# Second attention in fp32 on 32 rows with its input stage one batch at a time

## The chip, the cores and the metric

The kernel runs on one core of a Trainium2 chip. The metric is the device time of one launch in microseconds (us). The kernel before takes 284.78 us, the median of three runs (283.5 to 288.43). Its profiled execution spans 284.9 us from the first to the last instruction; no other time is given for that execution, so 284.9 is used as its own.

The engines are named as the profile names them: PE multiplies matrices and transposes by a product with the identity, DVE and POOL do elementwise work and reductions, ACT does exponentials, squares, roots, Gelu and copies, SP issues the DMAs. Each engine works through its own queue in order, and waits only on semaphores.

## The reference

```python
def cond(x, ...):                      # x: (4, 256, 128), 16 heads of 64
    xn = ln(x, g_norm); q = heads(xn @ Wq); k, v = split(xn @ Wkv)      # one k, v for all heads, one null key
    sim = l2norm(q)*q_scale @ (l2norm(k)*k_scale).T * 8 + bias(MLP of i-j), causal
    return ln(softmax(sim) @ v @ Wout, g_out)
def ffn(x, ...):                       # x: (4, 256, 128), 16 heads of 8
    h = rms(x, n1_w)
    q, k, v = rms(heads(h @ wq.T), qn_w), rms(heads(h @ wk.T), kn_w), heads(h @ wv.T)
    attn = softmax(where(causal, q @ k.T * 8**-0.5, -inf))              # the second attention
    ao = (attn @ v) @ wo.T;  ao[:, :, :32] = 0;  x = x + ao
    xf = rms(x, n2_w); wts = top2(softmax(xf @ gate_w.T))
    moe = sum of four experts (Gelu, SiLU, 4 layers, 3 layers), each times its wts;  moe[:, :, :32] = 0
    return x + moe
out = x + ffn(cond(x))
```

All arithmetic is fp32 in effect; what is bf16 in the kernels is split in parts or exact (identity, mask).

## The kernel before

Four batches (B) of 256 tokens are two tiles (T) of 128 tokens each. The order of all work is written out by hand for each engine; semaphores join them. PSUM is one tensor `banks` of 8 banks of 512 fp32 columns: `sc` (banks 0 to 3) holds scores and later FFN layers, `oa` (4 and 5) weighted values, `tm` (6 and 7, halves `zb` and `mb`) what is left: sums, transposes, projections, y.

*First attention.* For each batch b, `scores(b, c)` (L1239) makes six tiles of 1024 columns by products on 64 rows, `weights` (L546) takes the exponential, `weigh` (L888) multiplies by the bias table, `values` (L1272) and `sums` (L1292) follow, `inverse_sums` sends the inverse sums through DRAM, POOL multiplies (`normalised`, L389), and `out_product` (L1300) gives y. `stats_y` and `scaled_y` (L905 to L919) make x2 of it two batches later. In the last batch (b = 3) DVE also does `group_sums(0)` and `group_scaled(0)` for batches 0 and 1.

*Input of the second attention.* It runs in three groups: batches 0 and 1 together, then 2, then 3 (GROUPS). `turn2` transposes the normed x2 (L1312), `project2` multiplies by wq, wk and wv (L1322), ACT copies and squares (`group_read`, L529 to L532), DVE sums by head, ACT takes the square root (L537, with a table load, and one more to go back to Exp, L538), DVE inverts and scales (L872, L875). Then `split(b)` (L946 to L961) writes q and k as three bf16 parts each, so that six products of parts, 8 wide, fill 48 of 64 rows of a head; `turn_parts` (L1371, 16 bf16 transposes a call) and `operands_out` (L998, L1001) give the operands of two heads on 128 rows.

*Second attention.* `scores2(b, c)` (L1399) makes six tiles of 1024 columns in `sc`, two buffers: bf16 products on 128 rows, 256 columns wide for the first key tile (c = 0, 1, 3, 4) and 128 wide for the second (c = 2, 5). Each tile is ended by bf16 products of the identity with `later_bf` (L1403), which add -1e30 above the diagonal. `chunk2` (L585) takes the exponential, `values2` (L1421) multiplies by v and a column of ones, `evacuate2` (L590) copies, `turn_outputs` (L1433), `weighted_outputs` (L1007, L1009), `turn_back` (L1439), `out_product2` (L1445) and `add_attention` (L1014) end the batch, one batch behind the scores.

*Gate and FFN.* `gate(h)` (L1502, L1506) on PE and `gate_inputs(h)` on DVE give the logits for two batches; each of the two stands between other stages, with PE's queue waiting in it. Then for each batch eight layers (L1516), ACT's Gelu (L629), `silu_expert`, `down(b)` (L1553, 32 products) and `add_experts` (L1117). Gate weights for all tokens (some 20 small DVE operations, L1084 to L1109) follow the second gate.

## Time and profile before

| | |
|---|---|
| median of three runs | 284.78 us (283.5 to 288.43) |
| span of the profiled execution, taken as its own time | 284.9 us |
| PE busy (products / weight loads) | 225.1 us (79%) / 155.4 us (55%) |
| DVE busy | 160.6 us (56%) |
| ACT busy | 128.9 us (45%) |
| POOL busy | 74.2 us (26%) |
| mean granted clock of PE | 0.939 |

Busy shares are over the whole span. No engine is busy throughout, so the stages, and in each the wait that ends last, say more than the shares. A clock of 1.00 is 2.4 GHz, 0.50 is 1.2 GHz; a mean between them is a mix in time.

### The profile page before, as it was taken

What the parts mean: (1) busy time and instruction counts of PE and PEld (TensorE: products, weight loads), DVE (VectorE), ACT (ScalarE), POOL (GpSimd) and SP (SyncE); (2) the same over time, 40 slices, a digit from 0 to 9 for tenths busy, and PEclk for the clock granted to TensorE, in tenths of its full rate; (3) what the DMA queues carried; (4) which work ended last, traced back from release to release, by engine and by line L of the source; (5) the groups of instructions that cost most, each with busy time, mean ns of one, the idle gap of its engine ahead of it and who ended that gap; (6) DMA issues with size and microseconds to landing.
All of it is one profiled execution on the core that took longest, in us unless ns stands there. A gap on an engine that the chain in (4) does not pass through costs nothing.

```text
span 284.9 us, 4858 instructions
## 1 busy us (share of the span) xinstructions
PE 225.1 (79%) x1906; PEld 155.4 (55%) x1906; DVE 160.6 (56%) x335; ACT 128.9 (45%) x175; POOL 74.2 (26%) x77
## 2 busy tenths in 40 slices
PE   0386985798789989968916897698985996999993
PEld 0253544434345546533805584466663896898983
DVE  1988798271843664561494878938515134853313
ACT  0225895863724434420430537956576250424240
POOL 3518599800006054057006121000003003000000
PEclk9999999999999999995985699979999798699999
DMA  7800270000060240330060000000000000000000
GB/s 197 374 1 0 56 244 5 1 2 0 21 147 2 62 107 2 97 68 2 20 145 3 0 0 2 0 2 0 1 2 0 2 0 0 1 21 18 0 18 18
DMA packets 10067, 11.73 MB, mean 41 GB/s; under 512 B 928, under 2 KB 9648, under 8 KB 9792
## 3 DMA queue, kind: packets, MB, share of 16 engines
q1 hardware_dynamic: 10048, 11.47, 14.1%
q8 instruction: 13, 0.21, 0.3%
q14 instruction: 6, 0.05, 0.1%
HBM read 10.38 MB, written 1.09 MB: 40 GB/s over the span
## 4 chain that ended last, share of the span: by engine, by line
PE 55%; DVE 24%; ACT 10%; POOL 4%; issue 3%; DMA 2%; POOLq 0%; DVEq 0%; SPq 0%; ACTq 0%
PE banks L1516 13%; PE banks L1272 8%; PE banks L1239 5%; DVE probs L888 5%; PE banks L1300 4%; PE banks L1421 3%; PE banks L1553 3%; PE banks L1167 3%; PE banks L1371 2%; ACT probs L546 2%; PE banks L1292 2%; DMA rows<-in_rows 2%; PE banks L1399 2%; PE banks L1322 2%; ACT probs L585 2%
## 5 line engine op out<-in xcount | busy, mean ns | idle before, releaser
L888 DVE TENSOR_TENSOR probs<-probs,eb 128x1024 f32<-128x1024 f32 x24 | 29.4, 1242 | 32.1 <-ACT probs L546 32.1
L585 ACT ACTIVATE probs<-banks,shift 128x1024 f32<-128x1024 f32 x24 | 26.5, 1116 | 25.9 <-PE banks L1403 25.9
L1272 PE MATMUL banks<-probs,kvt 128*64 128x512 f32 (+1 forms) x128 | 25.8, 537 | 8.5 <-DVE probs L888 8.3
L546 ACT ACTIVATE probs<-banks,key_shift 128x1024 f32<-128x1024 f32 x24 | 25.9, 1112 | 12.0 <-PE banks L1239 11.6
L1239 PE MATMUL banks<-qt,kT 64*128 64x512 f32 x96 | 25.3, 628 | 2.6 <-ACT probs L546 2.1
L360 POOL TENSOR_TENSOR qin<-qss,minus_half 128x16 f32<-128x16 f32 x8 | 23.1, 2902 | 6.3 <-DVE qss L727 6.2
L1516 PE MATMUL banks<-keys_space,wb 128*128 (+1 forms) x72 | 20.9, 445 | 0.0
L1272 PEld LDWEIGHTS banks<-probs,kvt 128*64 128x64 f32 x128 | 8.4, 147 | 22.7 <-DVE probs L888 12.2
L1371 PE MATMUL banks<-ident_bf,parts 128*128 128x128 bf16 x128 | 10.2, 244 | 10.3 <-DVE parts L961 7.9
L1399 PE MATMUL banks<-qt 128*128 128x128 bf16 (+1 forms) x128 | 16.4, 266 | 1.9 <-ACT probs L585 1.1
L1117 DVE SCALAR_TENSOR_TENSOR x<-banks,ga,x 128x96 f32 (+1 forms) x32 | 10.2, 318 | 12.9 <-PE banks L1553 8.9
L1516 PEld LDWEIGHTS banks<-keys_space,wb 128*128 128x128 f32 x72 | 15.9, 227 | 2.6
L389 POOL TENSOR_TENSOR o_raw<-o_raw,spread 128x2048 f32<-128x2048 f32 x2 | 9.1, 4535 | 30.2 <-DMA spread<-softmax_inverse_sums 30.2
L1167 PE MATMUL banks<-wa,on 128*128 128x512 f32 x32 | 16.0, 622 | 1.2 <-DVE spread L733 1.2
L1371 PEld LDWEIGHTS banks<-ident_bf,parts 128*128 128x128 bf16 x128 | 8.8, 111 | 13.9 <-issue 9.9
L629 ACT ACTIVATE o_raw<-banks 128x512 f32<-128x512 f32 x12 | 7.2, 597 | 19.1 <-PE banks L1516 19.1
L1516 PE MATMUL banks<-o_raw,wb 128*128 128x256 f32 x64 | 15.3, 383 | 0.0
L389 POOL TENSOR_TENSOR on<-on,spread 128x2048 f32<-128x2048 f32 x2 | 9.9, 4932 | 18.9 <-DMA spread<-softmax_inverse_sums 18.9
L1421 PE MATMUL banks<-probs,v2f 128*32 128x256 f32 (+1 forms) x256 | 12.6, 340 | 2.2 <-ACT probs L585 2.2
L1399 PEld LDWEIGHTS banks<-qt 128*128 128x128 bf16 x128 | 10.7, 106 | 5.2 <-ACT probs L585 1.8
L1516 PEld LDWEIGHTS banks<-o_raw,wb 128*128 128x128 f32 x64 | 12.4, 194 | 1.9 <-ACT o_raw L629 0.2
L1239 PEld LDWEIGHTS banks<-qt,kT 64*128 64x128 f32 x96 | 7.8, 185 | 10.3 <-ACT probs L546 6.3
(214 smaller groups left out, 443.4 us busy)
## 6 DMA issues: line engine op xcount, KB each, us to landing
spread<-softmax_inverse_sums SPq DMA_DIRECT2D x16, 256.0 KB, 5.6
eb<-bias_table SPq DMA_DIRECT2D x4, 512.0 KB, 6.0
wb<-in_wb SPq DMA_DIRECT2D x1, 1842.0 KB, 10.8
wa<-in_wa SPq DMA_DIRECT2D x1, 1160.0 KB, 7.3
x<-in_x SPq DMA_DIRECT2D x1, 512.0 KB, 4.3
softmax_inverse_sums<-zin SPq DMA_DIRECT2D x4, 128.0 KB, 1.7
out<-x SPq DMA_DIRECT2D x4, 128.0 KB, 1.8
rows<-in_rows SPq DMA_DIRECT2D x1, 456.0 KB, 5.9
```

Source lines behind the costliest of these rows:

```text
L360: pool.tensor_tensor(out, ss, minus_half[:, 0:ss.shape[1]], ALU.pow).then_inc(s[done], 1)
L389: pool.tensor_tensor(ob[b % 2][:], ob[b % 2][:], spread[:], ALU.mult).then_inc(s["on_ready"], 1)
L546: nc_.activation(pb[c], sc[:, 1024 * (c % 2):1024 * (c % 2 + 1)], ACT.Exp, bias=key_shift[:, b, k:k + 1]).then_inc(s["exp_done"], 1)
L585: nc_.activation(pb[c], sc[:, 1024 * SLOT[c]:1024 * (SLOT[c] + 1)], ACT.Exp, bias=shift2[:, 3:4]).then_inc(s["exp2_done"], 1)
L888: v.tensor_tensor(p, p, w, ALU.mult).then_inc(s["mult_done"], 1)
L1167: last = mm(slot(t)[:, 512 * k:512 * (k + 1)], xb[:, b, P * i:P * (i + 1)], wa[:, A_Q + 512 * k:A_Q + 512 * (k + 1)], start=True, stop=True)
L1239: last = mm(out.rearrange("p (m i) -> p m i", m=rhs.shape[1]), lhs, rhs, start=True, stop=True)
L1272: last = mm(out, vn[:, b, part], rhs, start=(part == 0), stop=(part == 2))
L1371: last = turn(turned_bf[:, at:at + P], by_token[:, t, P * (4 * g + m):P * (4 * g + m + 1)], ident_bf[:])
L1399: mm(sc[:, at + wide * i:at + wide * (i + 1)], lhs, rhs, start=(i % (n // 2) == 0), stop=False, skip_group_check=True)
L1421: last = mm(out, v2f[:, part, 8 * g + 4 * k + r], rhs, start=(k == 0 and part == 0), stop=(part == 1), skip_group_check=True)
L1516: last = mm(sc[:, 512 * (n % 4) + S * o:512 * (n % 4) + S * (o + 1)], wb[:, w + HID * i + P * o:w + HID * i + P * (o + 1)], part, start=(i ...
```

## The change

*Scores.* `scores2(b, c)` makes three tiles of 2048 columns, all of `sc`, one buffer. The operands are fp32 on 32 rows: a row quarter holds four heads of 8. `kz` is k four times, each time with the rows of one head of four (`head_gain` holds the gains of that head and zero elsewhere), so a product of 32 rows gives one head's scores. For i in turn, four such products, one on each row quarter, go to four different banks. Tile 0 holds the second key tile (16 products of 128 columns) and ends with four bf16 mask products of 512 columns; tiles 1 and 2 hold the first key tile (8 products of 256 columns each), and there the zeros above the diagonal come from `causal` on DVE, a product with `keep` after the exponential. The split in bf16 parts, its transposes and its copies are gone.

*Input.* It runs for one batch at a time, in pieces that lie between others: for batch 0 within the last batch of the first attention, for batches 1 to 3 within the second attention of the batch before. The square root and the inverse are now Ln and Exp(-0.5 ...) on ACT, from one table with Exp, and one Newton step on DVE. Values go from PSUM straight into `v2f`, which is now there for all four batches.

*Order.* Outputs are transposed and weighted in two halves. The first gate lies within the second attention of batch 3, the second between FFN layers of batch 1, and gate weights are made for half the tokens at a time. y of batch 3 goes to bank 5.

```diff
-            def scores2(b, c, following=True):      # six tiles of 1024, two buffers
...
-                for i in range(n):
-                    m, e = divmod(8 * g + (4 * k if k < 2 else 0) + i, 2)
...
-                for j in range(2):
-                    bank = halves(sc[:, at + 512 * j:at + 512 * (j + 1)], n // 2)
-                    last = mm(bank[:, :, 0:P], ident_bf[:], later_bf[:, None, :].to_broadcast([P, n // 2, P]), start=False, stop=True,
-                              skip_group_check=True)
+            def scores2(b, c):
+
+                pe.wait_ge(s["operands2_ready"], b + 1)
+                if b or c:
+                    pe.wait_ge(s["exp2_done"], 3 * b + c)
+                else:
+                    pe.wait_ge(s["exp_done"], 6 * B)
+                for i in range(2 if c else R4):
+                    for q in range(R4):
+                        r = slice(32 * q, 32 * (q + 1))
+                        if c:
+                            last = mm(sc[:, 512 * q + S * i:512 * q + S * (i + 1)], kz[r, b % 2, 2 * (c - 1) + i, 0:P], qT2[r, b % 2],
+                                      start=True, stop=True)
+                        else:
+                            mm(sc[:, 512 * q + P * i:512 * q + P * (i + 1)], kz[r, b % 2, i, P:S], qT2[r, b % 2, P:S],
+                               start=(i == 0), stop=False, skip_group_check=True)
+                if c == 0:
+                    pe.wait_ge(s["v2f_cleared"], 1)
+                    for q in range(R4):
+                        last = mm(halves(sc[:, 512 * q:512 * (q + 1)], R4), ident_bf[:], later_bf[:, None, :].to_broadcast([P, R4, P]),
+                                  start=False, stop=True, skip_group_check=True)
...
+            def heads_normalised(b):
+
+                dve.wait_ge(s["r64_ready"], b + 1)
+                v.scalar_tensor_tensor(n64[0][:], v64[:], -0.5, r64[:], ALU.mult, ALU.mult).then_inc(s["norm_step"], 1)
...
+            def operands_out(b):
+
+                dve.wait_ge(s["qk2_turned"], b + 1)
+                src = zb if b else mb
+                v.tensor_tensor(kz[:, b % 2], src[:, None, S:2 * S].to_broadcast([P, R4, S]),
+                                head_gain[:, :, None].to_broadcast([P, R4, S]), ALU.mult)
+                v.tensor_copy(qT2[:, b % 2], src[:, 0:S]).then_inc(s["operands2_ready"], 1)
+
+            def causal(b, c):
+
+                dve.wait_ge(s["exp2_done"], 3 * b + c + 1)
+                p = pE[c - 1].rearrange("p (h i) -> p h i", h=8)[:, :, 0:P]
+                v.tensor_tensor(p, p, keep[:, None, :].to_broadcast([P, p.shape[1], P]), ALU.mult).then_inc(s["keep_done"], 1)
...
+            for b in range(B):
+                if b:
+                    exps2(b, 0)
+                    evacuate2(b - 1, 1)
+                exps2(b, 1)
+                if b < B - 1:
+                    front_raw(b + 1)
+                    front_square(b + 1)
+                exps2(b, 2)
+                if b < B - 1:
+                    front_values(b + 1)
+                if b:
+                    turned(b - 1)
+                evacuate2(b, 0)
+                if b < B - 1:
+                    front_roots(b + 1)
...
+            gate_sums(0)
+            gate_scaled(0)
+            weighted_outputs(2, 0)
+            gate_gain(0)
+            causal(3, 1)
+            weighted_outputs(2, 1)
+            causal(3, 2)
+            gate_logits(0)
+            add_attention(2)
...
+            gate_weights(0)
+            weighted_outputs(3, 0)
+            weighted_outputs(3, 1)
+            silu_expert(0)
```

PE, the last batch of the first attention. In these rows `ident,xc` is turn2, `wb,hT` a projection of the input stage, `qt,kT` a score tile of the first attention, `ident,qt` turn_heads, `sum_rows` the sums and `qt` alone a tile of the second attention. The kernel before:

```order
L1272 MATMUL banks<-px,kvt 64x4 x2
L1312 MATMUL banks<-ident,xc 128x128 x4
L1292 MATMUL banks<-probs,sum_rows 32x256 x4
L1292 MATMUL banks<-probs,sum_rows 32x128 x4
L1292 MATMUL banks<-px,sum_rows 32x2 x4
L1292 MATMUL banks<-probs,sum_rows 32x256 x4
L1292 MATMUL banks<-probs,sum_rows 32x128 x4
L1292 MATMUL banks<-px,sum_rows 32x2 x4
L1322 MATMUL banks<-wb,hT 128x384 x4
L1300 MATMUL banks<-wa,o_raw 128x128 x16
L1371 MATMUL banks<-ident_bf,parts 128x128 x32
L1399 MATMUL banks<-qt 128x256 x4
```

Now, from the third score tile of that batch:

```order
L1221 MATMUL banks<-qt,kT 128x512 x2
L1295 MATMUL banks<-ident,xc 128x128 x2
L1221 MATMUL banks<-qt,kT 128x512 x2
L1302 MATMUL banks<-wb,hT 128x256 x2
L1221 MATMUL banks<-qt,kT 128x512 x2
L1308 MATMUL banks<-wb,hT 128x128 x2
L1254 MATMUL banks<-probs,kvt 64x512 x2
L1254 MATMUL banks<-probs,kvt 64x2x128 x2
L1254 MATMUL banks<-px,kvt 64x4 x2
L1254 MATMUL banks<-probs,kvt 64x512 x2
L1254 MATMUL banks<-probs,kvt 64x2x128 x2
L1254 MATMUL banks<-px,kvt 64x4 x2
L1221 MATMUL banks<-qt,kT 128x512 x2
L1322 MATMUL banks<-ident,qt 128x128 x4
L1274 MATMUL banks<-probs,sum_rows 32x256 x4
```

What followed the last sums now lies between the score tiles, and PE's queue waits in it for the input stage of batch 0.

DVE in the same place (`hT` is front_gain, `n_...` the Newton step, `head_gain` the masked keys), the kernel after:

```order
L933 TENSOR_TENSOR x<-yn,rows 128x256
L824 TENSOR_TENSOR scratch<-x 128x256
L827 TENSOR_REDUCE sum_sq<-scratch 128x2
L856 SCALAR_TENSOR_TENSOR n_0<-v,r 128x64
L858 TENSOR_TENSOR n_1<-n_0,r 128x64
L860 SCALAR_TENSOR_TENSOR n_2<-n_1,r 128x64
L863 TENSOR_TENSOR qt<-qk_raw,n_2 128x256 x2
L872 TENSOR_TENSOR qt<-banks,head_gain 128x1024
L874 COPY qt<-banks 128x256
L831 TENSOR_TENSOR xc<-x,rs_rms 128x256
L845 TENSOR_SCALAR hT<-banks,cols 128x256
L885 RECIPROCAL rz<-banks 128x16
```

The normalising of batch 0 and its wait stand ahead of the last `weigh` of the first attention, and the operands behind it.

PE, the second attention of batch 2 after the change (`ident,keys_space` is turn_outputs, `ident,ao` turn_back, `wb,aoT` out_product2, `wa,on` out_product(3)):

```order
L1282 MATMUL banks<-wa,on 128x128 x16
L1339 MATMUL banks<-qt 128x128 x16
L1344 MATMUL banks<-later_bf,ident_bf 128x512 x4
L1383 MATMUL banks<-ident,keys_space 128x128 x4
L1336 MATMUL banks<-qt 128x256 x8
L1295 MATMUL banks<-ident,xc 128x128 x2
L1367 MATMUL banks<-probs,v2f 32x256 x4
L1367 MATMUL banks<-eb,v2f 32x128 x4
L1367 MATMUL banks<-probs,v2f 32x256 x4
L1367 MATMUL banks<-eb,v2f 32x128 x4
L1383 MATMUL banks<-ident,keys_space 128x128 x4
L1302 MATMUL banks<-wb,hT 128x256 x2
L1336 MATMUL banks<-qt 128x256 x8
L1389 MATMUL banks<-ident,ao 128x128 x2
L1308 MATMUL banks<-wb,hT 128x128 x2
```

out_product(3) stands ahead of the first tile of batch 2, and turn2(3), the rest of batch 1's values and project_heads(3) stand ahead of its later tiles.

## Rows read from the trace of the kernel before

**Rows 1.** The page, the chain that ended last: shares of the span by engine.
```profile
PE 55%; DVE 24%; ACT 10%; POOL 4%; issue 3%; DMA 2%; POOLq 0%; DVEq 0%; SPq 0%; ACTq 0%
```

**Rows 2.** Busy time by stage: window, its us, busy us (instructions) by engine, clock, DMA.
```profile
116.30:143.30 27.00, 22.57 (x205) 12.89 (x204) 12.55 (x19) 9.91 (x10) 10.13 (x6) 0.87 0.20 49
143.30:178.00 34.70, 22.75 (x216) 16.87 (x217) 25.69 (x61) 13.03 (x17) 8.40 (x10) 0.80 0.13 28
178.00:223.10 45.10, 36.19 (x451) 26.44 (x450) 25.14 (x51) 29.63 (x35) 3.96 (x6) 0.96 0.00 1
223.10:237.20 14.10, 14.10 (x78) 12.54 (x76) 4.00 (x8) 5.51 (x9) 1.36 (x3) 0.88 0.01 1
237.20:256.50 19.30, 16.89 (x84) 14.56 (x84) 11.81 (x37) 5.37 (x9) 1.09 (x1) 0.82 0.03 8
256.50:284.90 28.40, 23.75 (x142) 21.63 (x141) 9.43 (x25) 7.71 (x14) 0.00 (x0) 0.99 0.05 14
```

**Rows 3.** Chain of waits, pieces in order of time: start us, us, what.
```profile
105.47 2.98 PE banks L1272 x22
...
112.49 3.84 PE banks L1300 x32
...
119.81 0.42 DVE st L905 x2
...
123.30 0.44 DVE x L919
...
129.36 5.45 PE banks L1272 x23
```

**Rows 4.** Timeline, second attention's input: start, us, instruction, idle before it and releaser.
```profile
142.22 1.28 ACT L537 ACT_TABLE_LOAD   x1
...
149.92 1.86 PE L1371 MATMUL banks<-ident_bf,parts 128*128 128x128 bf16 x16 [6.64 <-DVE parts L961]
...
157.21 1.11 ACT L585 ACTIVATE probs<-banks,shift 128x1024 f32<-128x1024 f32 x1 [11.86 <-PE banks L1403]
```

**Rows 5.** Groups by form: busy us, mean ns of one, idle before and releaser.
```profile
L888 DVE TENSOR_TENSOR probs<-probs,eb 128x1024 f32<-128x1024 f32 x24 | 29.4, 1242 | 32.1 <-ACT probs L546 32.1
...
L585 ACT ACTIVATE probs<-banks,shift 128x1024 f32<-128x1024 f32 x24 | 26.5, 1116 | 25.9 <-PE banks L1403 25.9
...
L1403 PE MATMUL banks<-later_bf,ident_bf 128*128 128x512 bf16 x16 | 5.2, 411 | 0.0
...
L529 ACT COPY qk_raw<-banks 128x512 f32<-128x512 f32 x2 | 1.2, 586 | 2.0 <-PE banks L1322 2.0
...
L529 ACT COPY qk_raw<-banks 128x1024 f32<-128x1024 f32 x1 | 1.0, 1012 | 3.9 <-PE banks L1322 3.9
...
L843 DVE TENSOR_TENSOR xc<-x,rs_rms 128x256 f32<-128x256 f32 x2 | 0.9, 426 | 0.1
```

**Rows 6.** Chain of waits, full rows, row halves and column quarters of the array.
```profile
22.21 1.73 PE banks L1167 x4
...
108.45 1.92 PE banks L1239 x8
...
163.24 1.44 PE banks L1421 x32
```

**Rows 7.** Timeline of PE, a score tile and the column sums behind it.
```profile
101.86 1.13 PE L1239 MATMUL banks<-qt,kT 64*128 64x512 f32 x4
...
102.92 0.86 PE L1292 MATMUL banks<-probs,sum_rows 128*32 128x256 f32 x16
```

**Rows 8.** Chain of waits, FFN layers and down products.
```profile
242.33 10.69 PE banks L1516 x38
...
256.70 8.23 PE banks L1516 x38
264.93 3.54 PE banks L1553 x32
```

**Rows 9.** Timeline of POOL in the setup.
```profile
6.57 0.20 POOL L353 TENSOR_TENSOR ve_x<-mv_x,ln_eps 128x4 f32<-128x4 f32 x1 [3.38 <-DVE mv_x L742]
```

869 lines of the change are left out of this document (430 added, 439 removed).

## The prediction

> **What bounds the kernel now.** I read four views in this order: the stages (busy time by window), the chain of waits that ended last, the timeline of the stages that the change rewrites, and the groups of instructions by form for prices. The chain is 55% PE, 24% DVE and 10% ACT [rows 1]: not one engine but hand-overs between three. The stages [rows 2] show where. Up to 116.3 us the setup and three batches of the first attention run; the change hardly touches them. 116.3 to 143.3 is the last batch of the first attention, 143.3 to 178.0 the input of the second attention and its first batch, 178.0 to 223.1 the other three batches and the first gate, 223.1 to 256.5 two FFN batches with the second gate between them, and 28.4 us the other two FFN batches and the tail. The weak stage is 143.3 to 178.0: PE is busy for 22.8 of 34.7 us, at a granted clock of 0.80. In its timeline [rows 4] ACT loads a table for one square root, PE stands for 6.64 us until DVE has split q and k into bf16 parts, and ACT for 11.86 us until the first scores arrive.
>
> The trace's span is 284.9 us and the median of the runs 284.78, so a change against the trace is taken as one against the median. A move under 2% can't be told from none here.
>
> **The new tiles.** A score tile is now 2048 columns: 16 fp32 products on 32 rows each, in fours, the four on different row quarters and banks. The trace shows row halves side by side: two products of 512 columns on 64 rows take 0.96 us in sequence (1.92 for two tiles), two of the same width on 128 rows 1.73 us [rows 6]. Four 32-column products also run side by side: values2 needs 1.44 us for 16 products [rows 6]. If quarters behave like halves, each quarter sweeps as many columns in a new tile as a half does in an old one: 0.95 us, about 1.15 until the next engine sees it. The first tile of a batch adds four bf16 mask products of 512 columns, which I take at 0.21 each in sequence (0.41 with their latency [rows 5]), so 1.9 us. Bounds: 0.95 a tile with all four side by side, twice that if only two are, four times if none are. I take the first, because rows show both row halves and column quarters overlapping. The exponential of 1024 elements is 1.116 and a copy of 512 is 0.586 against 1.012 for 1024, so each further 1024 costs 0.85: 1.97 us for 2048, 5.9 a batch against 6.7 before. A causal product on DVE is like L888 (1.22), twice a batch; building the four masked key copies is the same size plus a 256-element copy, 1.6; 256-element operations are 0.43 [rows 5]. Gone: the split (8 operations, about 3.4 a batch), 32 bf16 transposes and six PSUM copies a batch, six table loads of 1.28. Scores and exponentials now alternate on one buffer of all four banks: three times 1.15 + 1.97, plus 0.95 for the mask, is 10.3 us a batch and nothing below.
>
> A column-tiled product follows a row-tiled one in this trace 1.06 us after its start [rows 7], against 0.96 in sequence: changing the tiling costs up to 0.1. The Trainium skill (TensorEngine Tiling, Key Properties) says that switching the tiling mode drains TensorE; the row allows it at most that 0.1, which over some 30 new switches would be 3 us, and I put that in the range. The same skill (TensorE: Matmul & The Clock Gate, Measured speedup vs the span model) gives 3.07 times for four row tiles instead of 4, which would add an estimated 0.27 to each of the twelve tiles, 3 us; no row here has four.
>
> **Stage to the end of out_product(2), before 143.3.** All times from here are those of the old trace's clock. In batch 2 DVE gets front_sums(0) (two operations of 0.42) ahead of weigh(2,4): batch 3 starts 0.8 later, at 117.1. Then, in order of who waits last: scores, exp and weigh(3,2) to 120.6; front_gain(0) 121.1; project_heads(0) 0.85; scores(3,4), value projection, values(3,0) and scores(3,5) to 127.2 on PE; exp(3,5) 128.65; two small activations 129.35; normalising q and k on DVE 1.5, 130.9; weigh(3,5) 132.1; operands_out(0) 133.7; the first new tile 135.7; values(3,1) 2.8, sums 1.5, out_product(2) 3.84 [rows 3] to 143.85. PE stands from 127.2 to 130.9. The trace shows what that does: after a stand of 3.9 us the same values() took 5.45 instead of 2.98 us [rows 3], at the clock's lower level, 1.2 instead of 2.4 GHz. I charge 2.6. Sum: 146.5, that is +3.2, with one projection and the first tile done.
>
> **Second attention, before 79.8 us (143.3 to 223.1).** Warm durations first.
> - Batch 0 after 144.1: tile 1.15, exp 1.97, copy (0.59 [rows 5]) and square (taken a little longer) of the next batch's q and k 1.3 on ACT, exp 1.97: 150.5. Then DVE is last: causal 1.2, scaled_y and front_sums 2.05, normalising 1.5: 155.4. Transposes 0.6 and operands 1.6: 13.7 us to scores2(1,0).
> - Batch 1: tile 2.15, exp 1.97, tile 1.15, exp 1.97, copy and square 1.3, exp 1.97, then values2 and two ACT operations 2.9, normalising and transposes 2.1, out_product(3) 3.84, which stands in PE's queue ahead of scores2(2,0): 19.3.
> - Batch 2: scores2(2,0) and its exp are covered. Behind out_product(3) the y of batch 3 goes through DVE and POOL (3.9 from first statistic to x2 [rows 3]; without the multiply between, and with the 0.2 until DVE sees it, 3.2), its squares, weighted_outputs(1,0) and scale 2.3, turn2(3) 0.3, values2(1,1) 1.7, evacuation 0.6, and only then exps2(2,1), which stands behind that evacuation on ACT; causal, weighted_outputs and front_gain(3) 2.35; project_heads(3) 0.9, ahead of scores2(2,2) on PE; tile 1.1, exp with its ACT neighbours 2.4; causal, head sums, roots, normalising 4.5; transposes and operands 2.4: 23.8.
> - Batch 3 up to the first FFN product: tile 2.1, exp 2.0, the gate's transposes that stand ahead of the next tile 0.4, tile, exp, tile, exp 6.25, values2 and out_product2 behind the last 0.95: 11.7.
>
> Sum with 0.25 for turn2(1): 68.8 warm, 11.0 less. But PE now stands at four places, for times like the 3.9 of that row: 5.4 before turn_heads(1), 2.7 before turn_heads(2), 4.0 before project_heads(3), 3.2 and 1.9 around turn_heads(3). At each I charge what the products behind it lose at the lower level while the chain waits for them: 2.35, 1.7, 1.7, 3.05: 8.8. Bounds: nothing, and the 20 us that all products of the stage would lose at half clock. Sum 77.6, that is -2.2.
>
> **FFN.** The first FFN batch now holds gate weights of half the tokens (14 small DVE operations, 3.6) ahead of weighted_outputs(3,0), a table load for Gelu behind the gate's exp, and values2(3,1) with its transposes: 16.2 against 14.1, +2.1. Gate 1 disappears as a stage: before, PE went from the end of down(0) at 237.2 to its next layer at 242.3 [rows 8] and the batch ran partly at the lower level (0.82 [rows 2]); now its transposes (0.45) and product (0.9) lie between layers. A batch takes 8.23 + 3.54 [rows 8], so 13.15 instead of 19.3: -6.2. The rest, 28.4, is unchanged; POOL's additional constants in the setup are covered, since POOL then waits 3.38 us for the first statistics [rows 9].
>
> Sum: +3.2 - 2.2 + 2.1 - 6.2 = -3.1. **Forecast 281.8 us**, within 2%, with its own range 277 to 288.
>
> **Rivals.**
> - *The clock holds (faster).* The products in the new stage come in shorter pieces but more often, and the charge of 11.4 (2.6 + 8.8) falls away or is covered by ACT and DVE: 270.4. For it: the old stage 178.0 to 223.1 had waits as well and was granted 0.96 [rows 2]. Against it: PE has less work left there, 44 of 68 us.
> - *The clock does not come back (slower).* From turn_heads(1) on, one stand follows another before PE has recovered. The chain then runs its own products, some 6 us a batch (tiles 3.85, transposes, values2), at half clock throughout: 24 more instead of 8.8, 297. The point from which it decides: a granted clock below about 0.7 between the first new tile and the first FFN product. The stage 143.3 to 178.0 had 0.80 with PE busy for 66% [rows 2].
> - *Quarters don't overlap fully.* In pairs only: 0.95 more on each of 12 tiles, 293. One by one: 2.9 each, 317. The change then doesn't do what it says.
> - *The input stage was not worth hiding.* It only moves into the last batch and into DVE's queue, where weigh(3,5) stands behind it: that is inside the forecast already (+3.2) and would show as values(3,1) ending after 142.
>
> **Numbers.** Forecast 0.46, of which 0.05 falls under 279.1; clock holds 0.32; clock stays low 0.13, of which a part ends below 290.5 (0.01); quarters in pairs or singly 0.09. Faster by over 2% (under 279.1): 0.37. Within 2%: 0.42. Slower (over 290.5): 0.21. The range has to reach both main rivals: 269 to 296 leaves the low tail, the coldest clock and the serial quarters out, some 0.2.
>
> **What would show it.** A c > 0 tile of 2048 columns at 1.1 us right, 2 us or 3.4 us wrong. ACT's exponentials of 2048 elements at 1.97, and no table load between the setup and the gate. First new exp at 136 to 138.6 and out_product(2) ending at 146. The distance from first tile to first tile: 19 and 24 us for batches 1 and 2. If PE stands much shorter at the named places, or the granted clock of the stage is above 0.9, the clock charges are wrong; if causal or operand products on DVE take over 1.4 us, DVE is later than I say. The first FFN product at 224 and the end 58 us after it.

## The result, and the profile after

The changed kernel takes 282.79 us (median of 20 runs, 280.45 to 286.44), the kernel before 285.5 (20 runs, 282.23 to 288.43): 0.994 times, with a 95% interval of 0.9917 to 0.9963. Measured again beside other kernels it was 281.97 against 284.22, ratio 0.9935 (0.990 to 0.9969). The gain is real and small, 1.7 us by the ratio and 2.7 by the medians; the ratio leaves disturbed runs out. Forecast were 3.1 us less, 281.8. The profiled execution took 282.01 us, its span is 280.3.

The chain by engine, which answers [rows 1], has hardly moved; the stages, which answer [rows 2], have (columns as there; the cuts are the same places in the program):

```profile
PE 57%; DVE 24%; ACT 9%; POOL 4%; issue 2%; DMA 2%; DVEq 0%; ACTq 0%
```

```profile
116.70:148.30 31.60, 24.09 (x245) 14.84 (x244) 18.15 (x26) 10.21 (x12) 7.94 (x5) 0.89 0.16 38
148.30:223.80 75.50, 52.91 (x588) 36.95 (x587) 36.04 (x76) 31.48 (x36) 10.84 (x12) 0.84 0.07 15
223.80:239.00 15.20, 15.20 (x119) 13.14 (x119) 10.36 (x38) 6.21 (x12) 2.49 (x3) 1.00 0.00 1
239.00:252.10 13.10, 13.10 (x83) 12.07 (x83) 5.96 (x19) 6.64 (x10) 0.00 (x0) 1.00 0.04 12
252.10:280.30 28.20, 23.51 (x140) 21.38 (x139) 11.80 (x38) 7.72 (x14) 0.00 (x0) 0.97 0.05 14
```

The last batch of the first attention is 4.6 us longer than before, the second attention (which in [rows 2] is two rows, 79.8 us together) 4.3 shorter, the first FFN batch 1.1 longer, the second 6.2 shorter. The chain of waits of the changed kernel, around the place where the input of the second attention now lies (start, us, what; it answers [rows 3]):

```profile
118.98 1.23 DVE probs L902
120.21 0.40 DVE hT L845
...
126.25 1.13 DVE probs L902
127.39 4.64 DVE xc L831
132.03 0.15 DVE n L856
...
132.71 0.77 DVE qt L863 x2
133.53 1.11 PE banks L1322 x4
134.64 2.88 PE banks L1274 x42
137.53 1.56 PE banks L1339 x32
139.09 0.97 PE banks L1344 x4
140.06 2.91 PE banks L1254 x22
142.97 1.54 PE banks L1274 x42
144.51 3.77 PE banks L1282 x32
148.28 0.22 PE banks L1295 x2
148.49 1.12 PE banks L1336 x16
```

One row does not fit: `front_scaled(1)` (xc, L831), 256 elements, forecast at 0.43 us, takes 4.64. And products behind PE's stand (the time in which its queue waits and it does nothing, here 6.07 us up to 133.53) run at half speed: the transposes (L1322) 1.11 instead of 0.6, the sums (L1274) 2.88 instead of 1.54. The new tile of 2048 columns is as forecast: 1.12 us (L1336), 1.56 with part of its time at the lower clock (L1339). Five stretches between 131 and 214 us of this trace were granted 0.50, that is 1.2 GHz; two of them, with the last part of the stand ahead of the first (columns as above):

```profile
127.50:131.60 4.10, 0.00 (x0) 0.00 (x0) 4.10 (x1) 1.51 (x3) 4.10 (x1) 1.00 0.00 0
131.64:138.46 6.82, 4.93 (x68) 3.60 (x72) 4.42 (x9) 0.00 (x0) 0.10 (x1) 0.50 0.01 2
158.94:165.77 6.83, 4.43 (x40) 2.94 (x40) 4.14 (x5) 0.00 (x0) 5.07 (x2) 0.50 0.01 2
```

### The profile page after: what moved, and what is told of

It reads as the page before. It is cut to its first block, busy times and chain, and to the rows that moved or that the text cites. A ratio compares the mean times of both kernels' runs of the same rounds, so it can differ in the third digit from the quotient of the medians.

```text
span 280.3 us, 4755 instructions
## 1 busy us (share of the span) xinstructions
PE 218.5 (78%) x1906; PEld 149.1 (53%) x1906; DVE 160.6 (57%) x338; ACT 120.0 (43%) x166; POOL 72.8 (26%) x80
## 4 chain that ended last, share of the span: by engine, by line
PE 57%; DVE 24%; ACT 9%; POOL 4%; issue 2%; DMA 2%; DVEq 0%; ACTq 0%
PE banks L1510 12%; PE banks L1254 6%; PE banks L1282 6%; DVE probs L902 5%; PE banks L1547 4%; PE banks L1221 4%; ACT probs L544 4%; PE banks L1274 3%; PE banks L1367 3%; PE banks L1149 3%; PE banks L1336 3%; PE banks L1339 2%; ACT probs L513 2%; DVE xc L831 2%; DVE probs L880 2%
## 5 line engine op out<-in xcount | busy, mean ns | idle before, releaser
L902 DVE TENSOR_TENSOR probs<-probs,eb 128x1024 f32<-128x1024 f32 x24 | 30.0, 1270 | 25.9 <-ACT probs L513 25.9
L544 ACT ACTIVATE probs<-banks,shift 128x2048 f32<-128x2048 f32 x10 | 19.7, 1968 | 30.8 <-PE banks L1344 20.6
L880 DVE TENSOR_TENSOR probs<-probs,keep 128x1024 f32<-128x1024 f32 x8 | 9.8, 1226 | 20.3 <-ACT probs L544 20.3
L373 POOL TENSOR_TENSOR o_raw<-o_raw,spread 128x2048 f32<-128x2048 f32 x2 | 9.8, 4918 | 31.4 <-DMA spread<-softmax_inverse_sums 31.4
L1510 PE MATMUL banks<-qt,wb 128*128 128x256 f32 (+1 forms) x72 | 17.4, 382 | 0.0
L1086 DVE SCALAR_TENSOR_TENSOR x<-banks,ga,x 128x96 f32<-128x96 f32 (+1 forms) x32 | 10.2, 318 | 10.2 <-PE banks L1547 7.4
L1322 PE MATMUL banks<-ident,qt 128*128 128x128 f32 x16 | 4.0, 398 | 15.2 <-DVE qt L863 15.2
L831 DVE TENSOR_TENSOR xc<-x,rs_rms 128x256 f32<-128x256 f32 (+1 forms) x6 | 13.3, 2213 | 4.0 <-POOL rs_rms L339 4.0
L1336 PE MATMUL banks<-qt 32*128 32x256 f32 x128 | 10.1, 432 | 5.1 <-ACT probs L544 5.1
L1274 PE MATMUL banks<-probs,sum_rows 128*32 128x256 f32 (+1 forms) x256 | 13.9, 353 | 0.0
L1510 PEld LDWEIGHTS banks<-qt,wb 128*128 128x128 f32 x72 | 13.1, 190 | 1.6 <-issue 0.2
L601 ACT ACTIVATE on<-banks 128x512 f32<-128x512 f32 (+1 forms) x16 | 8.7, 542 | 11.4 <-PE banks L1510 11.4
## 6 DMA issues: line engine op xcount, KB each, us to landing
wb<-in_wb SPq DMA_DIRECT2D x1, 1842.0 KB, 10.7
```

The costliest lines, as they stand in the source:

```text
L544: nc_.activation(pE[c - 1] if c else pL[b % 2], sc, ACT.Exp, bias=shift2[:, 3:4]).then_inc(s["exp2_done"], 1)
L831: v.tensor_tensor(xc[:, first:first + n], x2[:, first:first + n], rs_rms[:, 0:n, None].to_broadcast([P, n, D]), ALU.mult).then_inc(ready, 1)
L902: v.tensor_tensor(p, p, w, ALU.mult).then_inc(s["mult_done"], 1)
L1274: last = mm(out, sum_rows[:, 2 * g + e], rhs, start=(g == 0 and e == 0 and part == 0), stop=(g == 1 and e == 1 and part == 2), skip_group_ ...
L1336: last = mm(sc[:, 512 * q + S * i:512 * q + S * (i + 1)], kz[r, b % 2, 2 * (c - 1) + i, 0:P], qT2[r, b % 2], start=True, stop=True)
L1510: last = mm(sc[:, 512 * (n % 4) + S * o:512 * (n % 4) + S * (o + 1)], wb[:, w + HID * i + P * o:w + HID * i + P * (o + 1)], part, start=(i ...
```

## The experiments

Cuts as in [rows 2], from the end of `out_product(1)`, each read in the trace of its kernel (us), and the time measured. "Last batch" ends with `out_product(2)`, "second" with the first FFN product, "FFN 0" and "FFN 1" with `down(0)` and `down(1)`:

```
kernel               last batch  second   FFN 0   FFN 1 | median    ratio (95% interval)
before                  26.9      79.9     14.3    19.3 |
before, second trace    27.1      80.0     14.3    19.3 | 285.96    1.004  (0.999-1.009)
before, gate busy       27.0      79.9     14.3    18.4 | 283.94    1.000  (0.995-1.004)
gate alone              25.9      78.3     14.0    13.1 | 280.67    0.985  (0.981-0.988)
the change              31.6      75.5     15.2    13.1 | 282.79    0.994  (0.992-0.996)
 measured again         31.8      75.4     15.2    13.1 | 281.97    0.994  (0.990-0.997)
 scaled late            31.7      75.7     15.2    13.1 | 282.14    0.990  (0.987-0.994)
 POOL late              28.0      74.7     15.2    13.1 | 278.44    0.976  (0.972-0.980)
 gate as a stage        31.6      75.5     15.2    15.2 | 284.41    0.999  (0.995-1.003)
 quarters in order      32.9      83.7     15.2    13.1 | 290.88    one run
 mask on PE             31.8      75.9     15.2    13.1 | 282.9     0.992  (0.988-0.995)
 y(3) early             31.2      71.9     15.2    13.1 | 278.22    0.978  (0.972-0.984)
 PE busy                29.8      73.4     15.2    13.1 | 272.95    0.957  (0.953-0.960)
 busy, POOL late twice  26.9      67.9     15.2    13.1 | 270.37    0.948  (0.943-0.954)
 POOL twice, y(3)       28.0      72.0     15.2    13.1 | 275.39    0.970  (0.966-0.975)
 all three              26.9      67.7     15.2    13.1 | 268.63    0.945  (0.940-0.949)
 all three and mask     26.9      68.5     15.2    13.1 | 269.77    0.949  (0.944-0.953)
 trimmed                26.9      66.6     15.2    13.1 | 268.22    0.942  (0.938-0.947)
 trimmed and mask       26.9      62.9     15.2    13.1 | 265.24    0.932  (0.927-0.937)
```

A trace shows one execution, and that one need not be near the median: it took 278.63 for "gate alone" (2.0 below), 276.62 for "POOL late" (1.8 below), 277.67 for "PE busy" (4.7 above) and 270.23 for "all three" (1.6 above).

**Who holds DVE.** L831 occurs three times beside POOL's multiplication L373 (2048 elements, some 4.5 us) and is long each time. Either POOL holds DVE, whatever stands next there, or this instruction is slow by itself. First the instruction was moved:

```diff
                 if last:
-                    front_scaled(1)
                     heads_normalised(0)
...
                 if last:
                     operands_out(0)
+                    front_scaled(1)
```

> The changed kernel with one DVE instruction moved: front_scaled(1) (L831, 256 elements) behind operands_out(0) instead of ahead of heads_normalised(0). In the trace of the change this instruction took 4.72 us at 127.30, 4.77 at 106.41 and 1.97 at 162.32, against 0.43 at 189.74; each of the long ones ended 0.27 us after POOL's multiplication L373 that ran beside it. Theory 1 (POOL's multiplication keeps DVE from starting an elementwise operation with two SBUF operands, whichever it is): the first operation of heads_normalised(0) is now the one that is held, from 129.1 until POOL ends at 131.7; out_product(2) ends at 148.3 as before within 0.4, the time stays at 282.8 within 0.7. Theory 2 (this instruction by itself is slow, by its operands): heads_normalised(0) runs at 129.1, out_product(2) ends near 145.5, time near 280.

Its trace, timeline of DVE (start, us, instruction, idle before it):

```profile
129.80 2.74 DVE L856 SCALAR_TENSOR_TENSOR n<-v,r 128x64 f32<-128x64 f32 x1 [1.70 <-ACT r L505]
...
136.54 0.42 DVE L831 TENSOR_TENSOR xc<-x,rs_rms 128x256 f32<-128x256 f32 x1
```

The moved instruction takes 0.42, and a 64-element one (0.21 elsewhere) now takes 2.74 in its place, until POOL is done. Then POOL was moved:

```diff
                 pool.wait_ge(s["o_evac"], 2 * (b + 1))
+                if b == 2:
+                    pool.wait_ge(s["mult_done"], 6 * B)
```

> The changed kernel with one wait more on POOL: its multiplication for batch 2 (L373, some 4.5 us) starts only when DVE has done weigh(3,5), the last elementwise product of the first attention. Theory 1 (POOL's multiplication holds DVE): L831 takes 0.43 us at 127.4, heads_normalised(0) starts at 129.1, turn_heads(0) near 130.7 instead of 133.53; POOL multiplies from about 132 to 136.5, before out_product(2) needs it; out_product(2) ends near 145.5, time near 280 (2.8 less), and if PE's shorter stand (3.3 instead of 6.1 us) also keeps its clock at 2.4 GHz, 2 less again. Theory 2 (the instruction is slow by itself): 4.7 us at 127.4 though POOL is idle, time 282.8. A third way: POOL is now late for out_product(2), which would show as PE waiting at 141 to 143 for POOL, and no gain.

Timelines of DVE and of POOL:

```profile
126.32 0.42 DVE L833 TENSOR_TENSOR xc<-x,rs_rms 128x256 f32<-128x256 f32 x1
128.10 0.23 DVE L858 SCALAR_TENSOR_TENSOR n<-v,r 128x64 f32<-128x64 f32 x1 [1.36 <-ACT r L507]
...
130.69 1.22 DVE L874 TENSOR_TENSOR qt<-banks,head_gain 128x1024 f32<-128x1024 f32 x1
```

```profile
130.95 4.53 POOL L375 TENSOR_TENSOR o_raw<-o_raw,spread 128x2048 f32<-128x2048 f32 x1 [5.45 <-DVE probs L904]
```

4.3 us less by the medians, 0.976 instead of 0.994 by the ratios; in the traces 3.6 of it lie in the last batch. The first theory is shown. Not every DVE operation is held. In the trace of the change, timelines of POOL and of DVE in batch 3:

```profile
159.21 4.80 POOL L373 TENSOR_TENSOR on<-on,spread 128x2048 f32<-128x2048 f32 x1
```

```profile
160.84 1.22 DVE L872 TENSOR_TENSOR qt<-banks,head_gain 128x1024 f32<-128x1024 f32 x1 [1.21 <-PE banks L1322]
...
162.32 1.97 DVE L831 TENSOR_TENSOR xc<-x,rs_rms 128x256 f32<-128x256 f32 x1
```

`operands_out` (L872), one of whose operands comes from PSUM, starts in the middle of POOL's multiplication and takes its usual 1.22 us; L831 behind it, with both in SBUF, is held to the end. The Trainium skill (SBUF — State Buffer, SBUF: two separate sides) has this as an exclusive lock on a port pair that DVE and GpSimd share, held for a whole instruction, where DVE needs it for two SBUF inputs. The rows here agree, in both directions: in the trace of the change POOL's L373 took 5.29 us where it began beside a `weigh`, 4.80 where it began beside the second product of L863, and 4.54 and 4.55 the other two times.

**The gate alone**, in the kernel before, with both attentions and their input as they were:

```diff
             down(0)
-            gate(1, zb, mb[:, 0:4 * E])
-            with pe.Fori(1, B) as b:
+            first_layers(1)
+            gate_turn(1, zb)
+            last_layers(1)
+            gate_product(1, mb[:, 0:4 * E])
+            down(1)
+            with pe.Fori(2, B) as b:
```

(on DVE the gate's steps by halves, as in the change).

> The kernel before, with only the gate part of the change: the second gate's transposes and product lie between FFN layers of batch 1, and gate weights are made for half the tokens at a time (the first half ahead of the last weighted outputs). First and second attention and their input stage are as before. Theory 1 (the gate is worth its 6.2 us by itself, less about 1 for the first gate's weights, and everything else in the change costs some 3 us net): time near 280.3, ratio to before 0.982, below the changed kernel's 282.8. Theory 2 (the gate's gain exists only because the rest of the change leaves the FFN in another state; or the second gate's time is only moved): 283 to 285.5, ratio 0.992 to 1. Shown by the stretch from the end of down(0) to the end of down(1): 13.1 under theory 1, against 19.3 in the trace of before.

4.1 us less by the medians, 0.985. So the rest of the change costs 0.9% (0.994 against 0.985), some 2.6 us. The two first stages of this trace have the same code as before and are 2.6 us shorter (25.9 and 78.3 against 26.9 and 79.9): the low clock that the trace of before shows at 185.6 to 189.0 is missing, the stretches at 127.6 and 148.0 are shorter by half and by a quarter, and the `values(3, 1)` of [rows 3] takes 4.40 instead of 5.45. Was the traced execution of before an unusually long one?

> The kernel before as it is, for a second trace of it. My sum stood against its first trace (284.9 us span, five stretches at 1.2 GHz: 127.6 to 134.4, 148.0 to 161.7, 185.6 to 189.0, 223.1 to 226.6, 240.2 to 247.0); 1.7 us lie between span and time in the runs of the change, so that execution took some 286.6, against medians of 284.2 to 285.7. Theory 1 (the first trace is a slower execution by 1 to 2 us, and a low stretch that is not always there is the difference): the second trace spans 282.5 to 283.5, and one of the stretches at 185, 223 or 240 is shorter or missing. Theory 2 (traces of this kernel agree, and the difference lies elsewhere): span 284.5 to 285, the same five stretches.

The second theory: the same five stretches and the same 284.9 us of span, for an execution that took 286.59. The ten runs of this kernel went from 282.35 to 286.71. The two traces agree and yet stand 0.6 to 2.4 us above the medians of before (284.2 to 286.0). What the shorter executions do otherwise no trace of before shows, but the mean granted clock of each execution does. Of 102 executions of this kernel, those at 0.94 took 286.6 to 287.6 us, at 0.95 284.1 to 286.5, at 0.96 283.2 to 284.5 and at 0.968 to 0.974 281.6 to 283.1 (eight below 0.94 took 285.8 to 291.4). Both traces, at 0.939 and 0.94, are of executions with much of the lower level; the one of the gate alone, at 0.975, is of one with little.

**What the gate's term holds.** The changed kernel with the gate as a stage again:

```diff
-            first_layers(1)
             gate_turn(1)
-            last_layers(1)
             gate_product(1)
+            first_layers(1)
+            last_layers(1)
```

> The changed kernel with the second gate as a stage of its own again: gate_turn(1) and gate_product(1) ahead of first_layers(1) on PE, gate_logits(1) ahead of silu_expert(1) on DVE. Everything else as changed. If the two parts of the change do not depend on each other, the second gate between the layers is worth what it was worth alone with the first gate's price taken off (4.1 us net, some 5 without it): 287, ratio 1.007 to 1.012. If part of the 6.2 us that I read was the low clock of that trace (240.2 to 247.0), it is worth 4 only: 286.

Here the gate as a stage costs 2.1 us in its trace (15.2 against 13.1) and 1.6 by the medians: less than both expectations. The remaining 4.1 of the 6.2 needs the kernel before. Is it the clock?

```diff
             def gate(h, turned, logits):
+                if h:
+                    keep_busy(7)
                 pe.wait_ge(s["f_ready"], h + 1)
```

> The kernel before plus 13 bf16 products of 512 columns that nobody reads, in the second gate where PE stood: 7 behind down(0), 3 between the gate's transposes and its product, 3 behind that. The stretch from the end of down(0) to the end of down(1) is 19.3 us in both traces of before, with 1.2 GHz from 240.2 to 247.0, and 15.2 in the changed kernel with the gate as a stage of its own, at 2.4 GHz. Theory 1 (of the 6.2 us that the gate's term holds, some 3.5 are the clock, and most executions of before have that stretch): the stage takes 15.8, the time falls by 3 to 3.5 to some 281.5, ratio 0.988. Theory 2 (the low clock there is in the traced executions but not in most, which is why the medians differ by less than the traces): the stage takes 15.8 in the trace, the time falls by 1.5 at most, ratio 0.995 or more.

The granted clock is 1.00 throughout the gate, and the stage is only 0.9 us shorter (18.4, where 15.8 was expected); the time did not change. Its chain of waits shows what stood behind the clock:

```profile
241.61 0.18 DVE lg L1056
...
243.64 0.20 DVE g L1092
...
247.07 0.19 DVE ga L1109
247.28 0.33 DVE x L1117
...
250.30 0.70 DVE spread L1061
...
251.22 0.70 DVE o_raw L1065
...
252.14 3.81 PE banks L1563 x32
```

Logits and weights of all tokens, then `add_experts(0)`, then `silu_expert(1)` (L1061, L1065), for which `down(1)` (L1563) waits: 10.3 us of DVE. `down(1)` begins 14.6 us after the end of `down(0)`, where with PE at the lower level it was 15.5. Two bounds lay side by side, clock and DVE; splitting the gate takes both away, which is why the term of 6.2 came out exactly and for more than its reason.

**The clock.** Bf16 products of 512 columns that nobody reads, where PE stood:

```diff
+            def keep_busy(n, bank):
+                for _ in range(n):
+                    mm(halves(oa[:, 512 * bank:512 * (bank + 1)], R4), ident_bf[:], later_bf[:, None, :].to_broadcast([P, R4, P]),
+                       start=True, stop=True)
...
             values2(0, 0)
+            keep_busy(18, 1)
             turn_heads(1)
```

> The changed kernel plus 87 bf16 products of 512 columns whose result nobody reads, put into PE's queue at eight places where it stood idle: 20 before turn_heads(0), 18 before and 6 behind turn_heads(1), 8 before turn_heads(2), 6 before scores2(2,1), 14 before project_heads(3), 9 before and 6 behind turn_heads(3). Nothing else is changed. Theory 1 (the lower clock level in five stretches, 27.3 us together, follows PE's stands, and it costs what I read there: 2.5 + 2.0 + 1.5 + 2.3 + 2.1 = 10.4 us on the chain): no stretch at 1.2 GHz between 131 and 213 us, the products take 0.21 us each and fit in the gaps, time 273 to 276, ratio about 0.96. Theory 2 (the level does not follow the stands): the same five stretches remain, in them the added products take twice as long and overrun, time 283 to 290.

9.8 us less by the medians, 3.75% by the ratios (10.7 us): the clock does follow PE's stands, and at 10.4 I had read its price well. The trace, of an execution 4.7 us above the median, serves for the mechanism alone. It shows a second hold: POOL's multiplication of batch 3 began 0.32 us after DVE's instruction pair L863 and got between the two (timeline of DVE; 0.76 elsewhere). In seven other traces with the order of the change it began 0.33 or 0.34 us after that pair, and DVE's second instruction came first:

```profile
156.66 5.10 DVE L863 TENSOR_TENSOR qt<-qk_raw,n 128x256 f32<-128x256 f32 x2
```

```diff
+                if b == 3:
+                    pool.wait_ge(s["h2_ready"], 3)
```

> The kernel with the added products on PE (12 instead of 20 of them before turn_heads(0), since that gap shrinks to 3.2 us) and POOL's multiplication held back twice: for batch 2 until weigh(3,5), for batch 3 until front_scaled(2). In the trace of the kernel with added products alone, POOL's multiplication of batch 3 held the second half of heads_normalised(1) for 4.35 us (L863, 5.11 instead of 0.76) and that of batch 2 L831 for 4.3. Theory 1 (clock and hold are two costs that add): 272.95 less 2.8 at the first and 3 to 4 at the second: 266 to 268. Theory 2 (they overlap, since what DVE no longer waits for PE or ACT then sets): 270 to 272.

270.37, 2.6 us less than with the added products alone; 5 to 7 were expected if the two holds add to the clock. That lies nearer the second theory, but there is a simpler reading that this run does not exclude: the second hold, 4.3 us, was in the traced execution (granted clock 0.991, 277.67 us) and perhaps in no other of the six (0.995 to 1.00, 271.6 to 273.1). Then only the first hold was left to gain in most of them, and 2.6 is what it should give (2.8 was expected, 2.9 is the difference of the last batch in the traces).

**Where out_product(3) stands:**

```diff
-            turn_heads(2)
             pe.wait_ge(s["o2_evac"], 2)
             out_product(3)
+            turn_heads(2)
...
             turn_outputs(1, 0)
-            scores2(2, 1)
-            turn2(3)
             values2(1, 1)
+            scores2(2, 1)
+            turn2(3)
```

> The changed kernel with out_product(3) ahead of turn_heads(2) (PE stands there for 2.1 us) instead of behind it, values2(1,1) ahead of scores2(2,1), and on DVE stats_y(3) ahead of operands_out(2). Theory 1 (the place of out_product(3) sets batch 2: its y goes through DVE and POOL before exps2(2,1) can start at 192.64): y is there at 180.3 instead of 184.6, scaled_y at 183 instead of 186.55, exps2(2,1) starts near 189.5 instead of 192.64, time 3 us less, 280; the clock may also hold, since PE's longest stand there goes. Theory 2 (batch 2 hangs on turn_heads(2) and its operands, which now stand behind 3.6 us of out_product(3)): tile 0 starts no earlier than 184.5 and the time stays at 282.8 or rises by 1.

4.6 us less; `exps2(2,1)` starts at 189.09 instead of 192.64, as expected. Do the gains add? The change was measured once more beside these kernels.

> The kernel with all three but the added products: POOL's multiplication held back twice, out_product(3) ahead of turn_heads(2). The first alone gave 278.4, the second alone 278.2, the change 282.8. If hold and place add: 274; the stretches at 1.2 GHz remain where PE still stands (before turn_heads(1), project_heads(3), turn_heads(3)), so 6 to 7 us above the one with added products. If both gained the same time (a clock that came back earlier): 277 to 278.

> The kernel with POOL's multiplication held back (batch 2 until weigh(3,5), batch 3 until front_scaled(2)), out_product(3) ahead of turn_heads(2) with values2(1,1) and stats_y(3) moved as before, and 73 added products on PE (12, 18, 6, 6, 16, 9 and 6; none before turn_heads(2), where out_product(3) now stands). If the three causes (hold, place of out_product(3), clock) add: 270.4 less 3 for the place, 267.5, ratio 0.938. If the place of out_product(3) was worth its 4.6 us mostly by the clock (PE's stand of 2.1 us went with it), the added products have taken that already: 269.5 to 270.5.

> The changed kernel as it is, on the same chip and beside the same runs of before as the three others, so that the sum of the parts can be set against it: 282.8, ratio 0.994 as measured first. If the parts found so far (gate alone 0.985) and the rest (1 us more by my sum, 2.1 by the difference of medians) are right, it stays between 0.988 and 0.997.

Not fully. Hold and place give 275.4 (274 if they added). The change itself came to 281.97, ratio 0.9935, as expected. How much of the place's 4.6 us was the clock stays open. With added products the two traces differ by 0.3 us in this stage (67.91 to 67.65), the medians by 1.7 (270.37 to 268.63), and the intervals overlap. But PE was not at its upper level throughout in the trace of all three: its stage was granted 0.97, with 0.50 from 177.5 to 181, where the other was granted 1.00. Its six executions fall in two groups, three at 0.996 with 267.1 to 267.4 us and three at 0.99 with 269.9 to 270.4. The lower group stands near the 267.5 that was expected if the three gains add, the upper within the 269.5 to 270.5 expected if the place was mostly the clock. The added products are worth 6.8 us here (275.39 to 268.63).

**The mask.** Zeros of the first key tile by four more bf16 products on PE, no `causal` on DVE:

```diff
+                else:
+                    for q in range(R4):
+                        last = mm(halves(sc[:, 512 * q:512 * (q + 1)], 2)[:, :, 0:P], ident_bf[:], later_bf[:, None, :].to_broadcast([P, 2, P]),
+                                  start=False, stop=True, skip_group_check=True)
...
-                pe.wait_ge(s["keep_done"], 2 * b + g + 1)
+                pe.wait_ge(s["exp2_done"], 3 * b + g + 2)
```

> The changed kernel with the zeros of the first key tile made on PE too: each tile with c > 0 ends with four bf16 products of 256 columns of the identity with the mask, and the eight causal multiplications on DVE (1.23 us each) are gone. Same result. Theory 1 (DVE's multiplication is on the chain: it stands there at 154.95, 171.52, 194.65 and 202.97): each of these four goes, against 0.4 more in the tile before it, and DVE's other work comes earlier: 3 to 4 us less, 279 to 280. Theory 2 (tiles and exponentials taking turns on one buffer set the time): eight tiles 0.4 longer, 3.4 us more, 286. By the chain of the change I expect something between with the first ahead: 280.5.

> The kernel with all three (POOL held back, out_product(3) early, 73 added products on PE) and the zeros of the first key tile on PE instead of DVE. Alone the mask on PE changed nothing (282.9), but in its trace POOL's multiplication of batch 3 held DVE for 4.2 us (L860 took 4.41 at 158.80), which is excluded here. Theory 1 (DVE's causal multiplications are on the chain and the hold took their gain): 2 to 4 us less than with all three alone, 264 to 265.5. Theory 2 (tile and exponential by turns set the time): 2 to 3 more, 270.

Nothing, twice, and neither run was a clean test. In the first, POOL's hold fell on an operation of 64 elements on the chain (start, us, what; 0.23 elsewhere):

```profile
158.80 4.41 DVE n L860
```

In the second, added products overran DVE: 18 of them end at 155.5, and DVE had normalised at 154.4. So with POOL held back, the added products were cut to PE's gaps:

```diff
             turn_heads(2)
+            pe.wait_ge(s["o2_evac"], 3)
+            keep_busy(7, 0)
...
-            keep_busy(6, 0)
...
-            keep_busy(16, 0)
+            keep_busy(9, 0)
             project_heads(3)
```

> The kernel with all three, and its added products put where its own trace shows PE waiting: none before scores2(2,1) (6 of them, 1.40 us, stood on the chain at 182.31), 9 instead of 16 before project_heads(3) (3.45 us on the chain at 185.60), and 7 new ones behind turn_heads(2), where PE stood for 1.94 us and its clock fell for tile 0 of batch 2 and its mask (1.33 + 1.82 instead of 1.17 + 0.97). If the added products were themselves the rest of the bound: 1.4 + 1.2 us less, 266, ratio 0.936. If DVE and ACT set the time there anyway: 268.6 as before.

> The same with the zeros of the first key tile on PE, and the added products cut to the gaps of that kernel: 13 instead of 18 before turn_heads(1) (they ended 1.1 us after DVE had normalised, at 154.4 against 155.5), 4 instead of 16 before project_heads(3) (front_gain(3) was ready at 187.0, they ended at 189.5). With all three and the mask it took 269.8, no less than without the mask on PE. If only these overruns hid the mask's gain: 3 us less, 265 or a little under. If tile and exponential by turns set the time: no less than the kernel without the mask on PE, 266.

Now the mask on PE gives 3.0 us (268.22 to 265.24, ratios 0.942 and 0.932): DVE's multiplications are on the chain. The second kernel also has fewer added products (13 for 18, 4 for 9, 7 for 9), as DVE is ready sooner there. Their number is not the gain: in the trace of the first, PE still stands for 0.73, 1.48 and 1.07 us behind those three groups. Nor is the clock: the first kernel's trace has a stretch at 1.2 GHz from 206 to 209.5 that the second lacks, but an execution of it at a granted clock of 1.00 took 267.98 all the same. Trimming by itself gave 1.0 us in the trace and none that the times can tell. 265.24 us is the fastest version, 0.932 of before. PE's clock there is 1.00 from the last batch of the first attention to the FFN (columns as in [rows 2]):

```profile
117.00:144.00 27.00, 24.67 (x257) 14.43 (x256) 14.37 (x28) 10.23 (x12) 7.21 (x5) 1.00 0.21 45
144.00:209.30 65.30, 58.58 (x681) 39.91 (x679) 27.24 (x80) 32.46 (x38) 10.62 (x12) 1.00 0.09 20
```

**The quarters.**

```diff
-                for i in range(2 if c else R4):
-                    for q in range(R4):
+                for q in range(R4):
+                    for i in range(2 if c else R4):
```

> The changed kernel with the two loops of scores2 exchanged: all products of one row quarter (they share a bank) are issued before those of the next, the same products otherwise. In the trace of the change a tile with c > 0 (8 products of 256 columns) takes 1.12 us from its start until ACT sees it, the 16 products of 128 columns of tile 0 take 0.97 to 1.1. Theory 1 (the quarters run side by side only as long as neighbours in PE's queue are on different quarters): products of one quarter follow each other and only the last of one meets the first of the next, some 5 steps of 0.43 for c > 0, so 2.2 us, and 13 steps of 0.21 for tile 0, 2.8; 8 tiles of 1.1 and 4 of 1.8 more, about 16 us: 299. Theory 2 (PE looks further ahead than one product, order does not matter): 1.12 as now, 282.8. Fully in sequence: 3.4 a tile, some 28 us more, 311.

Half of each theory. Timeline of PE, batch 2: tile 0 takes 2.82 us (1.17 in the change), the tile with c > 0 still 1.17:

```profile
187.26 2.82 PE L1339 MATMUL banks<-qt 32*128 32x128 f32 x32
...
193.19 1.17 PE L1336 MATMUL banks<-qt 32*128 32x256 f32 x16 [1.71 <-ACT probs L544]
```

Two products in a row of 256 columns on one quarter cost nothing, four in a row of 128 columns lose much of the overlap. Number and width were changed together, so which of them decides was not shown.

## Why the prediction was right or wrong

Direction and range hold; the size does not: 3.1 us were forecast, 1.7 (ratio) to 2.7 (medians) came. In the traces the terms come to 4.6, more than forecast. So misses of both signs cancel in part, and that the sum came near is luck.

- **The step that failed is the first one, "to the end of out_product(2), +3.2".** It has front_sums, weigh and the normalising in DVE's order, and prices 256 elements at 0.43 from [rows 5]. POOL's multiplication, which now starts with them, is in no term. Measured are 4.6 from the end of `out_product(1)` and 5.0 from the start of the span; of this the hold, with the clock that goes with it, is 3.6. Without it the stage is 28.0, that is +1.1: what the term does count was put 2.1 too high, and a hold of 3.6 was put at nothing. That +4.6 lies near +3.2 is luck. The signs named for this stage failed with it: the first new exponential was due at 136 to 138.6 and could start at 140.06, `out_product(2)` was to end at 146 and ended at 148.3. The trace of before could have told. There one `weigh` (L888) that started beside the same multiplication took 2.02 us, the others 1.16 to 1.23:

```profile
89.79 2.02 DVE L888 TENSOR_TENSOR probs<-probs,eb 128x1024 f32<-128x1024 f32 x1 [5.29 <-ACT probs L546]
```

```profile
86.18 4.55 POOL L389 TENSOR_TENSOR o_raw<-o_raw,spread 128x2048 f32<-128x2048 f32 x1 [30.24 <-DMA spread<-softmax_inverse_sums]
```

  It ends 1.08 us after POOL. I read that group by its mean of 24, 1242 ns [rows 5], in which one long instruction disappears.
- **Second attention, -2.2 forecast, -4.4 in the traces.** The mechanism is right, the size half. From the first product of one batch's scores to the next it is 22.2 and 25.4 us for batches 1 and 2. The sign named 19 and 24, which leaves the clock's charges out; with 3.5 and 2.1 of the 8.8 put on them, a split that I made only afterwards, it is 22.8 and 25.9. The whole stage is 75.5 instead of 77.6. The first FFN product came at 223.8, forecast 224.05 (146.45 + 77.6), because this miss and the one before cancel.
- **Clock charge of 11.4 us.** Read in the trace of the change: 10.4. Taken away by the added products: 9.8. In the second attention PE stood for 4.72, 2.11, 3.36, 2.33 and 1.65 us at the places named, forecast 5.4, 2.7, 4.0, 3.2 and 1.9. The rival "the clock holds" named the right price; it was wrong that it would hold by itself.
- **First FFN batch +2.1:** +0.9 to 1.1. **Second -6.2:** -6.2 in the traces, but as a reason "PE stood and ran at the lower level" is half: DVE's chain of 10.3 us ended only 0.9 earlier. That the two gate terms together, -4.1, equal what the gate alone gave by the medians is chance: in the traces the gate alone gave 0.3 and 6.2, and the trace of before is of a long execution.
- **The base.** "A change against the trace is taken as one against the median" was wrong by 0.6 to 2.4 us: 284.9 is a span, and a span lacks 1.7 us of the time (280.3 and 282.01 in the change, 284.9 and 286.59 in before). Both traces of before stand above its median. So the traces differ by 4.6 us of span, the medians by 2.7: it is this step that makes the measured gain smaller than the forecast one, although the terms gained more. Against the trace with the gate alone, whose attentions have the code of before, the rest of the change is +2.9 in the two stages; forecast was +1.0 (that execution lies 2.0 below its median, the one of the change 0.8 below, so some 1.2 of the 2.9 may be the executions'). The hold alone, 3.6, is larger than that gap.
- **Tiles:** 1.12 to 1.18 us for 2048 columns, no more on changing the tiling. An added 0.27 a tile, which I had estimated from the 3.07 times of the Trainium skill (TensorE: Matmul & The Clock Gate, Measured speedup vs the span model), does not show: 1.12 is no more than the 1.15 forecast without it, and the trace decides. Quarters run side by side in this order of issue, and in the other order only partly.
- Open: which stretches at the lower level the shorter executions of before lack, what the place of out_product(3) is worth with the clock kept, and how many products of what width may follow each other on one quarter before the overlap goes.

## What to carry to other kernels

Before an operation is moved on DVE, look at what POOL does at the new time, in POOL's own timeline: where it worked on SBUF for 4.5 us here, the next DVE operation with two SBUF inputs waited for its end, whichever it was (L831, L856, L860, L863, L888), and the one with an operand in PSUM did not. Where PE's work shrinks but its stands stay, first ask what they cost in clock; here unread products in the gaps were worth more (9.8 us) than the whole change (1.7 to 2.7), and a cost that two bounds share shows only when both are gone.

## What the runs showed that I had not expected

- DVE held by POOL for up to 4.3 us at a time, by an instruction whose start against DVE's own shifted by 0.01 to 0.02 us from one trace to the next: a hold can come and go with a small shift (batch 3's fell on L831, where it cost nothing, in the change, and on L863 or L860 in two experiments).
- Two first stages of the same code that differ by 2.6 us between the traces of two kernels, with less of the lower clock level in the shorter one; and, in the kernel before, executions of one program from 281.6 to 287.6 us that fall in order of their mean granted clock. In the change they do not: those at 0.942 took 281.0 to 282.9, those at 0.949 282.4 to 283.7.
- Row quarters: 8 products of 256 columns side by side in 1.15 or 1.17 us in the two orders, 16 of 128 columns in 1.17 or 2.82.
